# A reordered transformer layer with experts on one core: waits, halves and sums at seven places

### What is the reference?

```
ada = (timestep_embed @ ada_w + ada_b)[:, None, :]
x1 = _ln(x) * (1.0 + scale1) + shift1
qkv = (x1 @ qkv_w + qkv_b).reshape(Bc, Tc, 3, H, DH)
attn = jax.nn.softmax(jnp.einsum('bthd,bshd->bhts', q, k) * scale, axis=-1)
x = x + gate1 * (attn_out @ out_w + out_b)
x2 = _ln(x) * (1.0 + scale2) + shift2
x = x + gate2 * (gelu(x2 @ ffn_w1 + ffn_b1) @ ffn_w2 + ffn_b2)
...
routed = jnp.einsum('enh,ne->nh', y, comb)
return (routed + sg * shared).reshape(orig)
```

### Which lines change?

No arithmetic is added or removed. The instructions of VectorE and ScalarE are the same in number, and TensorE's matmuls too; one semaphore is new.

1. **First projection.** The first group's 8 transposes signal twice, after the first slice and after the second, so that ScalarE's modulation needs the first alone. The first query tile (`first_projection`) multiplies the high halves as each comes, and the low ones last; before, it waited for both low halves.
2. **Low and high halves of groups 2 and 3.** `low1(2)` moves behind the first unit's `head`, `high1(3, m)` moves into the first unit's `attend`, behind each half's exponentials.
3. **The wait for the cleared sums** moves from ahead of the loop to the first `add_projection` of each pass, that is behind the second unit's `head`.
4. **The last sums of attention** move from the end of the last unit into the feed-forward layer's first chunk, one ahead of its low half and one behind.
5. **The copies of constants** move one chunk ahead, behind `modulate2(1)` and ahead of chunk 6's low half.
6. **The first `destinations`** moves from ahead of block 0 to behind block 0's last step.
7. **The last shared chunk's product** moves ahead of the last two sums of the chunk before.

```diff
@@ ScalarE
             def modulate1(g):
-                act.wait_ge(s_xhat_turned, g + 1)
+                if g == 0:
+                    act.wait_ge(s_turned_first, 1)
+                else:
+                    act.wait_ge(s_xhat_turned, g + 1)
...
+                    if scored:
+                        scored(m)
                     if more:
                         project(it, j + 1, m)
...
-            high1(3, 0)
-            high1(3, 1)
-            attend(0, 0, True)
+            attend(0, 0, True, None, lambda m: high1(3, m))
@@ VectorE
-            low1(2)
             modulate1(3)
             base = own
             head(0, 0, base)
+            low1(2)
             low1(3)
-            dve.wait_ge(s_acc_cleared, 16)
...
                     head(it, j + 1, base)
+                    if j == 0:
+                        dve.wait_ge(s_acc_cleared, 16)
                     add_projection(it, j)
...
             tail(it, BODY - 1, base, False)
-            add_projection(it, BODY - 1)
...
+            def add_last(m):
+                dve.wait_ge(s_outproj, KD * (UNITS - 1) + m + 1)
+                here = acc[:, m, N * (TG - 1):N * TG]
+                nc.vector.tensor_tensor(here, OP[m][:, :], here, ALU.add).then_inc(s_acc_added, 1)
...
+                    if g == 0 and c == 0:
+                        add_last(0)
                     low_half(hid_hl[:, (c + 2) % 4, 1], gelu_of(g, c), hid_hl[:, (c + 2) % 4, 0]).then_inc(s_ff_low, 1)
+                    if g == 0 and c == 0:
+                        add_last(1)
...
-                    if g == 0 and c == 6:
+                    if g == 0 and c == 5:
                         dve.wait_ge(s_consts_loaded, 16)
...
-            own = destinations(0, own)
             for i in range(BLOCKS):
...
                 low_hidT(i)
+                if i == 0:
+                    own = destinations(0, own)
...
-                shared_gated_up(i)
+                if i < SHARED - 1:
+                    shared_gated_up(i)
...
+                if i == SHARED - 2:
+                    shared_gated_up(SHARED - 1)
                 for a in sums[1:]:
                     add_result(a)
@@ TensorE
+                if g == 0:
+                    for c in range(KD):
+                        for b in range(BG):
+                            last = nc.tensor.transpose(TURN1[0][c][:, T * b:T * b + T], xhat1[0][:, b, c * P:c * P + P],
+                                                       id_sb[:, :])
+                        last.then_inc(s_turned_first if c == 0 else s_xhat_turned, 1)
+                    return
...
+            def first_projection():
+                order = [(k, s, m) for s, m in PARTS[0:2] for k in range(KD)] + [(k, 1, 0) for k in range(KD)]
+                for n, (k, s, m) in enumerate(order):
+                    if n < KD:
+                        pe.wait_ge(s_mod_high, k + 1)
+                        pe.wait_ge(s_wqkv0_high, 1)
+                    if n == KD:
+                        pe.wait_ge(s_wqkv_split, 1)
+                    if s == 1:
+                        pe.wait_ge(s_mod_low, k + 1)
+                    last = nc.tensor.matmul(PROJ[0][:, :], wqkv_hl[:, 0, m, k, 0:DH], tok_hl[:, 0, s, k],
+                                            start=n == 0, stop=n == len(order) - 1)
+                last.then_inc(s_proj, 1)
...
-            pe.wait_ge(s_mod_low, KD)
             for tile in range(6):
-                project(0, 0, tile)
+                if tile == 0:
+                    first_projection()
+                else:
+                    project(0, 0, tile)
```

3 lines of the change are left out of this document (2 added, 1 removed).

### What does the profiler show before the change?

One profiled execution on the slowest core, in us unless ns is written; L12 is line 12 of the kernel. 1 busy time (PEld: TensorE's weight loads), 2 busy tenths in 40 slices (PEclk: granted clock), 3 DMA queues, 4 the chain that ended last, 5 costly groups with the idle time before them and its releaser, 6 DMA issues.

```text
span 934.9 us, 17693 instructions
## 1 busy us (share of the span) xinstructions
PE 905.2 (97%) x5685; PEld 810.2 (87%) x5685; DVE 560.1 (60%) x1302; ACT 490.5 (52%) x1300; POOL 268.9 (29%) x218
## 2 busy tenths in 40 slices
PE   7899999999999999998999989999998999999997
PEld 6788888889898889897988867888887999999986
DVE  5645554635455545466555657985777755555687
ACT  3544454545454454544454546665565766666722
POOL 3030300302103021027000044467755444444400
PEclk9989999999999999999999999999999999999999
DMA  6999999301010010012000220144927334437482
GB/s 206 335 303 258 298 277 287 95 1 51 1 48 3 3 51 1 1 52 91 23 1 23 70 81 23 32 170 133 358 95 245 114 114 126 117 109 234 128 281 91
DMA packets 81285, 115.26 MB, mean 123 GB/s; under 512 B 6953, under 2 KB 69806, under 8 KB 80944
## 3 DMA queue, kind: packets, MB, share of 16 engines
q1 hardware_dynamic: 38144, 55.80, 18.9%
q10 hardware_dynamic: 36192, 41.12, 16.6%
q0 software_dynamic: 6864, 17.19, 5.0%
HBM read 54.35 MB, written 59.60 MB: 122 GB/s over the span
## 4 chain that ended last, share of the span: by engine, by line
PE 89%; DVE 6%; DMA 3%; ACT 1%; issue 1%; POOL 0%; SPq 0%; DVEq 0%; ACTq 0%
PE bank L1526 50%; PE bank L1901 9%; PE bank L1610 6%; PE bank L1924 6%; PE bank L1589 6%; PE bank L1859 3%; PE bank L1598 3%; DMA acc<-h_even 2%; PE bank L1912 2%; PE bank L1886 2%; PE bank L1534 1%; PE bank L1768 1%; DVE work L1050 1%; PE bank L1543 1%; DVE negm L1043 1%
## 5 line engine op out<-in xcount | busy, mean ns | idle before, releaser
L981 DVE TENSOR_TENSOR hid_area<-bank,hid_area 128x256 fp32r<-128x256 f32 (+3 forms) x242 | 124.1, 514 | 155.4 <-ACT hid_area L727 112.1
L1526 PE MATMUL bank<-tok_area,arena_a 128*128 128x512 f32 x768 | 207.7, 406 | 4.9 <-DVE tok_area L981 3.9
L1526 PEld LDWEIGHTS bank<-tok_area,arena_a 128*128 128x128 f32 x768 | 138.6, 191 | 30.9 <-DVE tok_area L981 4.3
L712 ACT ACTIVATE work<-bank,negm 128x128 f32<-128x128 f32 x256 | 90.8, 369 | 97.2 <-DVE negm L1043 97.1
L705 ACT ACTIVATE work<-bank,bqk_sb 128x512 f32<-128x512 f32 x128 | 88.4, 691 | 70.4 <-PE bank L1526 70.4
L1526 PE MATMUL bank<-arena_a,tok_area 128*128 128x256 f32 x768 | 108.6, 291 | 0.0
L649 POOL DMA_INDIRECT ys<-y_ring,dest x79 | 78.3, 992 | 100.2 <-ACT y_ring L888 79.1
L431 POOL TENSOR_TENSOR arena_a<-raw,fixed 128x1536 fp32r<-128x1536 f32 x7 | 19.6, 2804 | 293.9 <-DMA bv_sb<-in_bv 293.9
L1901 PE MATMUL bank<-wE,hid_area 128*128 x474 | 97.0, 340 | 2.8 <-DVE hid_area L981 2.4
L1526 PEld LDWEIGHTS bank<-arena_a,tok_area 128*128 128x128 f32 x768 | 97.0, 193 | 0.0
L1526 PE MATMUL bank<-hid_area,x_area 128*128 128x512 f32 x384 | 96.1, 399 | 0.0
(11 more groups left out here) (181 smaller groups left out, 1538.8 us busy)
## 6 DMA issues: line engine op xcount, KB each, us to landing
hs<-h_even ACTq DMA_DIRECT2D x1, 36448.0 KB, 153.6
work<-hs SPq DMA_DIRECT2D x79, 134.0 KB, 2.4
we_raw<-in_we SPq DMA_DIRECT2D x16, 608.0 KB, 8.2
y_all<-ys SPq DMA_DIRECT2D x8, 1024.0 KB, 9.9
raw<-in_wqkv SPq DMA_DIRECT2D x8, 768.0 KB, 5.1
work<-in_x SPq DMA_DIRECT2D x4, 512.0 KB, 5.8
acc<-h_even SPq DMA_DIRECT2D x1, 2048.0 KB, 19.2
raw<-in_w SPq DMA_DIRECT2D x2, 1024.0 KB, 5.9
```

The lines of the kernel that those rows point to most:

```text
L712: last = nc.scalar.activation(probs[:, m, i], SC_BANK[m][:, i * T:i * T + T], ACT.Exp, bias=negm[:, m, i:i + 1], scale=SCALE, accum_out=rs ...
L981: return nc.vector.tensor_tensor(target, whole, high.bitcast(f32), ALU.subtract)
L1526: last = nc.tensor.matmul(out_ap, stationary(s), moving(m), start=start and i == 0, stop=stop and i == len(PARTS) - 1)
```

### What were the times without the change?

| | |
|---|---|
| median of 3 runs | 934.96 us (933.8 to 937.46) |
| profiled execution, its own time | 936.71 us |
| its span, first to last instruction | 934.9 us |
| PE busy | 905.2 us, 97% of the span |
| PE weight loads | 810.2 us, 87% |
| DVE, ACT, POOL busy | 560.1, 490.5, 268.9 us (60%, 52%, 29%) |
| mean granted TensorE clock | 0.99 of full |

### What was predicted before the run?

TensorE, busy 97% of the span, was taken as the bound. Terms 2.1 + 1.2 + 1.4 + 2.1 + 0.7 = 7.5 off the median 934.96 gave 927.5 us (chance 0.60), range 921.5 to 931.5.

### What happened to the run time?

Run time went down by 1.5%.

| kernel | median (runs) | beside it, kernel before | ratio, 95% interval |
|---|---|---|---|
| changed, first measured | 922.39 (920.88 to 925.16) | 936.21 | 0.9853 (0.9833 to 0.9873) |
| changed, again | 926.28 (924.05 to 932.46) | 938.58 | 0.986 (0.9842 to 0.9879) |
| changed, a third time | 925.63 (924.07 to 927.53) | 937.90 | 0.9879 (0.9857 to 0.9902) |

The change makes the kernel 1.2 to 1.5% faster. The first medians lie 13.8 us apart, the later ones 12.3. The profiled execution of the first measurement took 920.88, with a span of 919.1 (before: 936.71 and 934.9). It is the fastest of the 13 executions of the changed kernel in the table, so the gains read from it are the upper end.

A forecast was written before the change was run, and what follows sets the result against it.

The forecast's parts named there:

- first rival: Second unit: maximum and division pass ahead of GpSimd's split, so the cleared-sums wait gains 6.7; 922.9 us, chance 0.25.
- the collision: Second unit: GpSimd's split holds VectorE's division, TensorE idles 3.0 us and the slower clock loses 1.66 more.
- First projection, 0: First projection: product starts earlier, but the next transposes still wait for VectorE's norm at 20.73; gain 0.
- The wait for the cleared sums, 2.1: Loop entry, with groups 2 and 3's halves: clean gain 6.7, cut to 3.7 by GpSimd's split, to 2.1 by clock.
- Last sums 1.2: Attention's end: the feed-forward low half stands between the two last sums, TensorE starts by 547.2 instead of 548.40; 1.2.
- constants 1.4: Feed-forward layer: cast and copy pass in a gap between GpSimd's instructions, second group's start at 571.93 moves by 1.4.
- last product 0.7: Last shared product: no longer waits for two sums, ready at 928.45 instead of 929.21; gain 0.7.
- Destinations, 2.1: Second block: TensorE's 2.44 wait goes, expert 10's load then limits; gain 2.1, ends 0 (slow load) and 3.4 (none).
- The third rival, more collisions: Next two weight loads: splits also catch divisions, each costing 4.8; 937.1 us, chance 0.04.
- Two readings of the lock: VectorE operations with both operands in SBUF stand still while GpSimd computes; those reading PSUM go through.

The follow-up runs named there:

- `wait_back`: Changed kernel with only the wait for the cleared sums put back ahead of the loop: 930.81 us, 0.992 of the kernel before.
- `late_back`: Changed kernel with its four late edits (last sums of attention, constants, first destinations, last shared product) put back: 932.79 us, 0.9963 of the kernel before.
- `wo_later`: Changed kernel with GpSimd splitting the first pair's output weights after the fourth group's norm: 925.59 us, 0.9866 of the kernel before.
- `again`: The changed kernel measured once more with nothing edited: 926.28 us, 0.986 of the kernel before.
- `wait_alone`: Kernel before with only the wait for the cleared sums moved to the first sum: 935.17 us, 0.9958 of the kernel before.
- `hold_only`: Changed kernel with the second pair's weight split waiting for the second unit's last division: 928.00 us, 0.9901 of the kernel before.
- steered kernel: Changed kernel with first output weights split later, second pair's and feed-forward weights' splits held behind divisions: 919.63 and 920.46 us, 0.9809 and 0.9815 of before.

### Why was the prediction right, and where it was not?

The time lies in the range and has the sign forecast, but the gain is 12.3 to 13.8, and the forecast had 7.5. The first median, 922.39, is the first rival's (922.9), which the range took in, and not the forecast's (927.5). The later ones, 926.28 and 925.63, lie near the forecast, but that is luck as far as the traces show: of the three traces of the changed kernel one has the collision, and beside it stand losses near 30 us and at the loop's second pass, which are in no term of the sum. The two runs that undo a part, `wait_back` (4.5) and `late_back` (7.2), make 11.7 together, an estimate across two series that leaves little of the 12.3 for a third cause.

- **First projection, 0: right**, with its reason. The transposes stay (20.73, 20.64, and 20.64 without the edit), and the split that held the low half is what does it (`wo_later`, 0.6).
- **The wait for the cleared sums, 2.1: the size was wrong in the first trace, and the step that failed is "so the split still starts at 51.73".** The output came at 51.13 as worked out (51.5), but the transfer's landing was taken from one execution as if the order fixed it. The reason given, that the load lies in the queue behind the clearing, which TensorE's product allows, names the wrong gate: SyncE waits 12.0 us in the kernel before, and 12.4 in the first changed trace, for VectorE's last low half, long after the clearing was issued (28.17 and 28.07). That half ends nearly where it did, and the load is issued 0.26 later than before (41.11 and 40.85); it took from 10.8 to 13.5 us in the eight traces of the table. The mechanism was right where it happened and its price nearly so (`again`: 3.5 and 1.6, against 3.0 and 1.66); it happened in 2 of 8, and in one of the three of the changed kernel itself. The usual case was the first rival, to which 0.25 was given, and the term was 6.95 in the first trace, not 2.1.
- In the medians the wait is worth less than in the first trace's ledger: 4.5 (`wait_back`) and 3.4 (`wait_alone`).
- **Last sums 1.2, constants 1.4, last product 0.7: right** (1.25, 1.5, 0.65 and a drift of 0.3 ahead of it). The copy passed, by 0.07 us.
- **Destinations, 2.1: undersized.** The wait went as forecast (2.0), but the term took 1.3 back for a late load of expert 10, by the median over all 16 transfers of the earlier trace rows, 8.2. The median of the six at this place was 6.4, as the row below shows, and nothing was lost. The half clock behind the wait, 1.4, stayed away too: that was the sum's upper end, 3.4. With the wait put back (`late_back`) it stayed away as well, so this part may be the execution's.

```profile
DMA to landing us min/median/max: 4.6/6.4/8.9
```

- **Not in the sum: the clock elsewhere and the feed-forward weights' split.** The first trace gained 1.3 between 60 and 455 us, of which 0.7 lies at the wait of 3.17, behind which the clock did not fall. No edit does that, and in all nine later traces without the gated splits there it fell again; it is luck of the execution.
- **The third rival, more collisions, did not come true in the time.** At the next two loads a division is caught in several traces (both in `again` and `hold_only`, one in the kernel before), but TensorE waits 0.37 there and loses 0.6, not 4.8. The large collision, at the feed-forward weights, stood in the kernel before already (3.17); only `wait_alone` made it longer (7.62).
- The Trainium skill's rule that was weighed against the change ("SBUF — State Buffer", section "SBUF: two separate sides": the loser of the shared port is blocked for the winner's whole instruction) is borne out wherever a trace shows a catch: a negation of 128x4 takes 2.55 and 2.96 instead of 0.17. Whether that cost time at the second unit was a matter of a transfer's landing within about 1 us.
- **Two readings of the lock don't hold as written.** Not every operation between SBUF operands stands still: the reciprocal of 128x4 takes its 0.17 at 54.78, inside GpSimd's instruction from 53.04 to 55.79. And the row given for operations that read PSUM, 547.67, lies behind GpSimd's instruction (545.56 to 547.40) and shows nothing; the sum from PSUM at 545.68 in the same trace, 0.69 long and inside that instruction, does. The term for the destinations leans on the second reading, and it held there.

What stays open: how often the unit is caught in executions without a profile, what makes the load's time vary (no run took the clearing of 36 MB away), and how much of the steered kernel's lower median is the gates' and how much the places that scatter by themselves.

### What carries over to other kernels?

When a wait is taken away, look at what runs beside the time that is won: here GpSimd's splits held up VectorE, and a gain of 7 us became one of 2 to 7 by where a transfer landed. Don't take a landing from one execution; take its spread, and give the rivals their chances from that. Where two engines exclude each other, try to start the long one on the event that ends the other's use (here the unit's last division): at the feed-forward weights this gained 4.3 us in each of three traces, and the kernel with all three splits steered was the fastest measured, though a single gate did not show in the median. And before a wait is taken for fixed, look up in the list of waits what the transfer's issue waits for.

### What did the runs show of the hardware?

- The same wait of 3.2 us near 430 left the granted clock at 1.00 (2.4 GHz) in the first changed trace and brought it to 0.50 (1.2 GHz) for 3.4 to 6.8 us in others. Between 26.3 and 28.9 us it fell in 10 of the 14 traces, for 3.4 to 6.8 us; in `again` it fell at 27.01, during 32 products of 16 columns (24.34 to 28.74), with no wait longer than 0.99 us in the 7 us ahead of it, while the first changed trace ran the same products at 1.00.
- At the loop's second pass TensorE waited for nothing that the profile names ("issue"): not at all in three traces (the first changed one among them), 0.24 to 1.10 us in six, and 1.87 to 3.46 in five, in four of them with half clock behind it. It is the largest wait left in the steered kernel.

```profile
182.13 2.50 PE L1550 MATMUL bank<-tok_area,arena_a 128*128 128x512 f32 x5 [2.54 <-issue]
```

- A load of 1.15 MB from one queue (weights and biases of a pair of heads) beside a clearing of 36 MB took 10.0 to 13.5 us from issue to use in ten traces, with the same order of issues.
